# A graph network's message arrays merged into one, and its zeroing moved from the record pass to the counting of edges

## The edit

The three arrays `messages_first` (3,328 bytes a row: terms, then the embedding), `messages` (2,304 bytes) and `messages_back` (2,400 bytes) become one array, `messages`, of 72,192 rows of 864 float32 (3,456 bytes): first the 256 float32 of the embedding, then up to 1,200 bfloat16 of terms. All expansions and the backward layer scatter into it; those without embedding store with an element offset behind it. The array is zeroed in 423 transfers of 128 x 1,152 float32 on SyncE's queue in the counting stage, after the zeroing of the records and before the stores of the source windows; the counting stage's end waits for them. The zeroing pieces in the record pass are gone, from SyncE's queue and from ScalarE's.

```diff
--- before.py
+++ after.py
@@ -89,8 +89,9 @@
 
     SENT = 2 * B + 1
     ROW = B * 3 * D
-    ROW0 = ROW + 2 * B * G
     ROW1 = B * 3 * MSG
+    UROW = B * G
+    LINE = ceil_div(UROW + ROW1 // 2, 32) * 32
     assert W % 2 == 0
     assert E == EC * P and EC == BT * K * R5 and EC % HB == 0 and REC == 56 and W <= P and K * W <= 512
     assert NBLK * B < BIG and NBLK * B / HS16 < 65504
@@ -110,9 +111,9 @@
         return [sem(f"{name}{g}") for g in range(n)]
 
     rec_dram = nc.dram_tensor("records", [NBLK * B, REC], F32).ap()
-    msg0_dram = nc.dram_tensor("messages_first", [NBLK, ROW0 // 2], F32).ap()
-    msg_dram = nc.dram_tensor("messages", [NBLK, ROW], BF16).ap()
-    back_dram = nc.dram_tensor("messages_back", [NBLK, ROW1], BF16).ap()
+    line_dram = nc.dram_tensor("messages", [NBLK, LINE], F32).ap()
+    terms_dram = line_dram.bitcast(BF16)[:, 2 * UROW:2 * UROW + ROW1]
+    msg_dram, back_dram = terms_dram[:, 0:ROW], terms_dram
     swin_dram = nc.dram_tensor("src_windows_of_edges", [ceil_div(EC, P) * P, P], BF16).ap()
     sent_dram = nc.dram_tensor("src_places_weights_and_blocks", [NBLK, SENT], F32).ap()
     srel_dram = nc.dram_tensor("src_places", [NG * B, P], BF16).ap()
@@ -166,10 +167,8 @@
 
 
         NBAT = BT * R5
-        zeroed = [d.rearrange("(p n) f -> p (n f)", p=P) for d in (msg0_dram, msg_dram, back_dram)]
-        PIECES = [(ceil_div(n, NBAT), n - (NBAT - 1) * ceil_div(n, NBAT)) for n in (NG * ROW0 // 2, NG * ROW, NG * ROW1)]
+        zeroed = line_dram.rearrange("(p n) f -> p (n f)", p=P)
         FZ = 1152
-        assert all(0 < min(n) and max(n) <= (FZ if k == 0 else 2 * FZ) for k, n in enumerate(PIECES))
         fill = scoped(early, "fill", [P, FZ], F32)
         with ExitStack() as s0:
             def tmp(name, shape, dt=F32):
@@ -225,6 +224,7 @@
             sent_slots = sent_dram.rearrange("(p n) f -> p (n f)", p=P)
             MANY, MORE = NS * REC // FZ, NS * REC % FZ
             MANY_SENT, MORE_SENT = NG * SENT // FZ, NG * SENT % FZ
+            MANY_LINE, MORE_LINE = NG * LINE // FZ, NG * LINE % FZ
             SOON = MANY // 5
             with nc.Block() as block:
                 @block.vector
@@ -411,6 +411,10 @@
                         sp.dma_start(sent_slots[:, bass.ds(n * FZ, FZ)], fill[:, :]).then_inc(s_fill, 16)
                     if MORE_SENT:
                         sp.dma_start(sent_slots[:, MANY_SENT * FZ:NG * SENT], fill[:, 0:MORE_SENT]).then_inc(s_fill, 16)
+                    with sp.Fori(0, MANY_LINE) as n:
+                        sp.dma_start(zeroed[:, bass.ds(n * FZ, FZ)], fill[:, :]).then_inc(s_fill, 16)
+                    if MORE_LINE:
+                        sp.dma_start(zeroed[:, MANY_LINE * FZ:NG * LINE], fill[:, 0:MORE_LINE]).then_inc(s_fill, 16)
 
                     for t in range(NWT):
                         m = min(P, EC - t * P)
@@ -494,7 +498,8 @@
                     sp.wait_ge(v, mark["shift turned"])
                     sp.dma_start(delta_dram, shift_t[0:W, :]).then_inc(s_out, 16)
                     sp.wait_ge(s_out, 16 * 6)
-                    sp.wait_ge(s_fill, 16 * (MANY + (MORE > 0) + MANY_SENT + (MORE_SENT > 0)))
+                    sp.wait_ge(s_fill, 16 * (MANY + (MORE > 0) + MANY_SENT + (MORE_SENT > 0) +
+                                           MANY_LINE + (MORE_LINE > 0)))
 
                 @block.tensor
                 def _(pe):
@@ -552,15 +556,7 @@
             attr = edge_attr.rearrange("(p n) f -> p n f", p=P)
             swin_rows = swin_dram.rearrange("(a n) p -> a (n p)", a=1)
             table = ps_c[0:W, 0:W]
-            s_zero = sem("s1_first_zeroed")
-
-            def piece(i, first, g, k):
-
-                many, begin = PIECES[k]
-                of = fill[:, :] if k == 0 else fill[:, :].bitcast(BF16)
-                if first and g == 0:
-                    return zeroed[k][:, 0:begin], of[:, 0:begin]
-                return zeroed[k][:, bass.ds(i * (R5 * many) + ((g - 1) * many + begin), many)], of[:, 0:many]
+
             AHEAD = 2
 
             def batches(engine, step):
@@ -603,13 +599,11 @@
 
                     def step(i, first, g, last):
                         attrs(i, first, g)
-                        sp.dma_start(*piece(i, first, g, 0)).then_inc(s_zero, 16)
                         later(windows_of, i, first, g, last, AHEAD)
 
                     for g in range(AHEAD):
                         windows_of(0, True, g)
                     batches(sp, step)
-                    sp.wait_ge(s_zero, 16 * NBAT)
 
                 @block.scalar
                 def _(act):
@@ -640,15 +634,12 @@
                         later(place_high, i, first, g, last, 1)
                         silu(i, first, g)
                         later(attributes, i, first, g, last, 1)
-                        for k in (1, 2):
-                            act.dma_start(*piece(i, first, g, k)).then_inc(s_back, 16)
                         later(fields, i, first, g, last, 1)
                     place_high(0, True, 0)
                     fields(0, True, 0)
                     act.wait_ge(s_one, 1)
                     attributes(0, True, 0)
                     batches(act, step)
-                    act.wait_ge(s_back, 2 * 16 * NBAT)
 
                 @block.vector
                 def _(dve):
@@ -812,7 +803,7 @@
         idx = sb("idx", [P, NG], I32)
         idx_d = sb("idx_d", [P, NG], I32)
         slot_rows = rec_dram.rearrange("(g p k) f -> p g (k f)", p=P, k=B)
-        u_view = msg0_dram.rearrange("(g p) f -> p g f", p=P)[:, :, ROW // 2:ROW0 // 2]
+        u_view = line_dram.rearrange("(g p) f -> p g f", p=P)[:, :, 0:UROW]
         srel_row = srel_dram.rearrange("(a n) p -> a (n p)", a=1)
         drel_row = drel_dram.rearrange("(a n) p -> a (n p)", a=1)
 
@@ -1149,10 +1140,10 @@
             c.step(dve.tensor_tensor(rest, rest, to[:, :, 1, :], ALU.subtract))
             c.step(dve.tensor_copy(to[:, :, 2, :], rest))
 
-        def expand(table, width, weighted, to_dram):
+        def expand(table, width, weighted):
 
             extra = width - D
-            length = to_dram.shape[1]
+            length = UROW + ROW // 2 if extra else ROW
             per = 2 if weighted else 1
             UC = 2 * CH // per
             UT = UC * RC
@@ -1212,8 +1203,8 @@
                         return (u - d) // UC % RC, (u - d) % UC
 
                     def terms(c, n, j):
-                        of = stage[:, c, n, 0:ROW // (2 if extra else 1)]
-                        return (of.bitcast(BF16) if extra else of).rearrange(
+                        of = stage[:, c, n, UROW:length].bitcast(BF16) if extra else stage[:, c, n, :]
+                        return of.rearrange(
                             "p (a k j f) -> p a k j f", a=2, j=3, f=D)[:, :, :, j, :]
 
                     @block.tensor
@@ -1346,7 +1337,7 @@
                             u = c * UC + n
                             act.wait_ge(x_times, i * UT + (bw + u + 1))
                             if extra:
-                                act.copy(stage[:, c, n, ROW // 2:length].rearrange(
+                                act.copy(stage[:, c, n, 0:UROW].rearrange(
                                             "p (a k f) -> p a k f", a=2, f=extra),
                                          rows_of(u, D, width)).then_inc(x_extra, 1)
                             act.copy(terms(c, n, 0), left(u)).then_inc(x_first, 1)
@@ -1379,6 +1370,7 @@
                     @block.gpsimd
                     def _(pool):
                         last_block = pool.to_reg(NBLK - 1)
+                        lines = line_dram if extra else line_dram.bitcast(BF16)
 
                         def turn(i, first):
                             for c in range(RC):
@@ -1390,8 +1382,8 @@
                                         lone_wait(pool, x_out[q], i * (UT // 2) + (bo + (c + 1) * (UC // 2)))
                                 for g in range(CH):
                                     pool.indirect_dma_start(
-                                        to_dram, bass.IndirectOffsetOnAxis(ap=row_d[:, c, g:g + 1], axis=0),
-                                        stage[:, c, g, :], None,
+                                        lines, bass.IndirectOffsetOnAxis(ap=row_d[:, c, g:g + 1], axis=0),
+                                        stage[:, c, g, :], None, element_offset=0 if extra else 2 * UROW,
                                         bounds_check=last_block, oob_is_err=False).then_inc(x_st[c], 16)
                         turns(pool, TURNS, turn)
                         for c in range(RC):
@@ -1413,11 +1405,10 @@
             bc = e * RC * TURNS
             ba = bc * CH
             bl = e * TURNS * 16
-            wide = of_dram.dtype == F32
             in_order = of_dram.rearrange("(g p) f -> p g f", p=P)
             acc_flat = acc[:, :, :].rearrange("p w f -> p (w f)")
             with ExitStack() as s:
```

(17 more changed lines are left out.)

## The program it belongs to

```python
edge_index = jnp.stack([src, dst])                      # 400,000 edges, 12,500 nodes, 48 features
h = jnp.maximum(_layernorm(x), 0.0)
x = x + _L0_gnn_ref(h, w, b, src, dst, edge_weight)     # relu(segment_sum(weight * (h @ w)[src], dst) + b)
h = jnp.maximum(_layernorm(x), 0.0)
x = x + _L1_gnn_ref(h, edge_index, edge_attr, ...)      # gated messages from dst, summed by src
h = jnp.maximum(_layernorm(x), 0.0)
x = x + _L2_gnn_ref(h, edge_weight, edge_index)         # two weighted propagations, averaged
h = jnp.maximum(_layernorm(x), 0.0)
x = x + _L3_gnn_ref(h, edge_index, weight, bias)        # three propagations of a Chebyshev convolution

# _L1_gnn_ref
gate = silu(edge_attr @ W1.T + b1) @ W2.T + b2          # edge_attr: 400,000 x 40
gate = gate + sum(emb[atom_z[src]] * (emb[atom_z[dst]] @ adaptW.T), -1)
msg = gate * h[dst] * (cw * mj)[:, None]
agg = segment_sum(msg, src, num_segments=N)
```

## Baseline

| | us |
|---|---|
| median of 3 runs | 19,537.91 (19,533.38 to 19,606.9) |
| the profiled execution's own time | 19,580.66 |
| span of its profile | 19,578.9 |
| busy: TensorE matmul / weight load | 11,865.4 / 9,562.1 |
| busy: VectorE / ScalarE / GpSimd | 12,126.6 / 7,708.5 / 7,907.0 |

### One profiled run, no edit

The page is one execution under the profiler, slowest core; times in us unless marked ns, Lnnn a source line. Parts: engine busy times, 40 slices in busy tenths (PEclk is TensorE's granted clock), DMA queues, the critical chain, the costliest instruction groups (busy, mean ns, idle before and its releaser), DMA issues. The chain is left out here.

```text
span 19578.9 us, 602322 instructions
## 1 busy us (share of the span) xinstructions
PE 11865.4 (61%) x196858; PEld 9562.1 (49%) x198692; DVE 12126.6 (62%) x26117; ACT 7708.5 (39%) x21623; POOL 7907.0 (40%) x7745
## 2 busy tenths in 40 slices
PE   5666666666660046676776656666675676666667
PEld 4444444444440035564544544555464464455457
DVE  8444444444442246678997776676676666666665
ACT  0111111111111225574445644654473374365355
POOL 0555555555556634401332045225405603622630
PEclk8666666666665569998888989998995596587578
DMA  7444444444445547777998777787697888878876
GB/s 297 155 154 153 152 153 154 152 153 154 153 153 152 146 135 282 260 264 273 340 331 236 267 246 261 238 272 261 214 304 260 282 277 278 298 260 279 298 253 212
DMA packets 2039793, 4485.12 MB, mean 229 GB/s; under 512 B 383650, under 2 KB 820608, under 8 KB 2038902
## 3 DMA queue, kind: packets, MB, share of 16 engines
q1 hardware_dynamic: 1422358, 3108.06, 50.6%
q0 software_dynamic: 437168, 1034.15, 13.9%
q10 hardware_dynamic: 180144, 341.27, 4.7%
HBM read 2732.28 MB, written 2060.98 MB: 245 GB/s over the span
## 5 line engine op out<-in xcount | busy, mean ns | idle before, releaser
L1392 POOL DMA_INDIRECT messages<-exp_stage,exp_block_rows x2820 | 3002.5, 1065 | 5297.8 <-ACT exp_stage L1373 2384.1
L797 POOL DMA_INDIRECT records<-rec,row_i x3125 | 3145.5, 1007 | 2794.3 <-DVE rec L706 1937.3
L1535 PE MATMUL sum_sums<-sum_slots,sum_onehot 128*128 128x48 bf16 (+1 forms) x94752 | 2726.7, 183 | 969.7 <-DVE h L1461 753.7
L1535 PEld LDWEIGHTS sum_sums<-sum_slots,sum_onehot 128*128 128x128 bf16 x94752 | 2568.2, 96 | 1165.8 <-issue 1136.4
L1258 PE MATMUL exp_rows<-tab,h 128*128 x13536 | 1848.2, 314 | 1211.2 <-issue 575.4
L1252 PE MATMUL exp_rows<-tab,h 128*128 x40608 | 1726.2, 194 | 1060.6 <-DVE exp_times L1302 422.0
L1492 ACT ACTIVATE sum_onehot<-iota_b,sum_late_places 128x128 bf16<-128x128 bf16 x5922 | 1945.1, 391 | 800.0 <-PE sum_sums L1535 748.1
L1258 PEld LDWEIGHTS exp_rows<-tab,h 128*128 128x128 bf16 x13536 | 1390.0, 136 | 1669.1 <-issue 1663.6
L693 DVE TENSOR_TENSOR rank<-ps_l,by_d 128x490 f32<-128x490 f32 x625 | 415.0, 664 | 2380.7 <-remote 2287.5
L1252 PEld LDWEIGHTS exp_rows<-tab,h 128*128 128x128 bf16 x40608 | 1580.6, 100 | 497.0 <-issue 289.1
L1373 ACT CAST exp_stage<-exp_rows 128x576 bf16<-128x576 f32 x1692 | 1071.8, 639 | 1786.2 <-PE exp_rows L1258 1453.3
(11 more groups left out here) (302 smaller groups left out, 23301.4 us busy)
## 6 DMA issues: line engine op xcount, KB each, us to landing
exp_places<-src_places SPq DMA_DIRECT2D x1692, 512.0 KB
sum_slots<-messages SPq DMA_DIRECT2D x1410, 576.0 KB, 5.3
messages_first<-fill SPq DMA_DIRECT2D x624, 375.5 KB
sum_slots<-messages_back SPq DMA_DIRECT2D x282, 600.0 KB, 5.3
messages_back<-fill ACTq DMA_DIRECT2D x624, 270.8 KB
sum_slots<-messages_first SPq DMA_DIRECT2D x282, 576.0 KB, 5.5
messages<-fill ACTq DMA_DIRECT2D x624, 260.0 KB
l_places<-dst_places SPq DMA_DIRECT2D x282, 512.0 KB
```

Source lines behind the costliest of these rows:

```text
L797: pool.indirect_dma_start(rec_dram, bass.IndirectOffsetOnAxis(ap=row_i[:, g, k:k + 1], axis=0), rec[:, g, k, :], None).then_inc(put[g], 16)
L1392: pool.indirect_dma_start(to_dram, bass.IndirectOffsetOnAxis(ap=row_d[:, c, g:g + 1], axis=0), stage[:, c, g, :], None, bounds_check=last_ ...
L1535: last = pe.matmul(sums[:, c % RS, g, 0:width], onehot[:, c % RS, g * B + k, :], of[:, n * width:(n + 1) * width], start=n == 0, stop=n == ...
```

## Forecast, written ahead of the run

The prediction took GpSimd's 1,316 us wait in the record pass as the most to regain: +580 us exposed zeroing - 1,150 us returned = -570 us, giving 18,970 us, range 18,750 to 20,120.

## Timing with the edit

New time over old: 1.0287, so slower.

The changed kernel takes 20,119.38 us (median; 20,111.11 to 20,178.2), the kernel before 19,545.96 us in the same comparison: a ratio of 1.0287 (95% interval 1.0271 to 1.0303), some 573 us slower.

What follows compares the result with a forecast made beforehand.

Steps and rivals of the forecast that it cites:

- The later propagation stages: Stages after the record pass: as many bytes read and written as before, in rows further apart, put at nothing.
- The exposed zeroing: Counting stage, SyncE's queue: 249 MB need 658 us, about 80 us hidden, so about 580 us exposed; called nearly certain.
- the window stores would stand behind the zeros: SyncE's queue in the counting stage: stores of the windows queue behind the zeroing, helping expose about 580 us.
- the return from the record pass: Record pass: without 579 MB of zeroing, 1,150 of GpSimd's 1,316 us wait for VectorE's gated records comes back.
- The other reading named in the prediction: Record pass: dribbles come from indirect stores or the loop, pass length stays, about 20,100 us; chance of slower 0.39.
- instruction supply: Record pass: one possible source of TensorE's dribbles, held up by zeroing writes; most of GpSimd's wait would then go.

## Looking back

### Why the prediction was wrong

The main cause of the outcome: the changed kernel zeroes 249 MB in front of the record pass, most of it while nothing else can run (from 460 to 960 us no compute engine has an instruction). That starts the pass 537 us later (at 1,017.1 us instead of 480.5), and the pass, freed of 579 MB of zeroing, gives nothing back: 5,441 us before, 5,498 after. With the merged array kept and its zeroing put back into the pass, the kernel took 19,562 us against 19,527 of the kernel before, so the place of the zeroing makes nearly all of the 573 us, and the merging of the arrays next to none. The later propagation stages, which the prediction put at nothing, agree within 7 us each.

- **The exposed zeroing was right, and a little too large.** The prediction put 580 us, from 658 us of transfer at the 379 GB/s seen in the kernel's first 250 us, less 80 us hidden under counting. Alone on the queues the zeroing ran at 419 GB/s, which makes 595 us of 249 MB; the shift was 537, so 58 us were hidden. The Trainium skill's page "DMA: Bandwidth & Descriptors", section "Where 436 GB/s comes from", gives 435 GB/s as the ceiling of the SBUF ports, and says that between device memory and SBUF the memory side, about 358 GB/s, binds. The trace stays under the first and runs above the second: 419 GB/s at a DMA share of 1.02. The prediction also said rightly that the window stores would stand behind the zeros: one of ScalarE's waits for such a store lasted 535.4 us.

- **The step that failed is the return from the record pass.** TensorE's weight loads come in dribbles, a few at a time, in gaps that the profile calls "issue" because no wait it shows ends in them. The prediction's sum took these dribbles for the work of the zeroing writes, and let 1,150 of the 1,316 us go that GpSimd waits for VectorE's records. The pass became 57 us longer. It took 5,441, 5,489 and 5,498 us with 579, 249 and 0 MB zeroed in it, at DMA shares of 0.48, 0.29 and 0.18, so less of that traffic does not shorten it.

- **What sets the pass is GpSimd's indirect stores.** They come mostly in runs of ten, the five of each of two batches, 1.27 us apart, and while a run lasts most of TensorE's completions reach VectorE and ScalarE late, while the updates of VectorE and ScalarE themselves are on time. In the changed kernel 330 of 625 batches had the matmuls that find the edges' places signalled over 3 us late, by 6.8 us in the mean, and the signal came within 2.5 us of the end of a store, in 311 of the 330 more than 0.5 us behind it, which is the pause after a run (inside a run the gaps are 0.3 us). With three stores in a batch the pass took 4,144 us and 308 completions were late, by 4.5 us; with one, 2,649 us and none, and VectorE was busy 99% of the time. Of that last step a part is the clock, granted at 1.00 of 2.4 GHz with one store and at 0.63 in the mean, between the levels of 1.2 and 2.4 GHz, with five. So the 1,316 us that GpSimd waited were a wait for a chain that its own stores had held up: not a loss that less zeroing could return.

- **It is not their bytes.** With rows of 32 bytes instead of 224 the pass still took 5,415 us, in a run on another chip, and one store took GpSimd 0.99 us in the mean, as in the changed kernel. Whether it is the number of stores or of the rows that they write, 128 each, no run separates. The Trainium skill's page "DMA: Bandwidth & Descriptors", section "SWDGE vs HWDGE vs iDMA", says that DMAs from GpSimd have their descriptors computed and written by GpSimd's own cores, a pair for each operation; a length of store that does not depend on the bytes agrees with that. Why TensorE's completions wait meanwhile is not shown by any run here.

- **The other reading named in the prediction, that the dribbles come from the indirect stores or from the loop itself, was the right one in its first half**, with its time of about 20,100 us. The loop was not it: TensorE's instructions and loop were the same with one store in a batch, and its loads for the places then waited 13 us on "issue" in 2,500 us instead of some 900 us in the pass. Nor was it instruction supply: from 1,100 to 6,400 us of the changed kernel the instruction queues moved one packet (line below). The Trainium skill's page "Runtime: NRT & Kernel Launch", section "Instruction fetch mechanics", says that a taken branch to a target outside the pages at hand stalls an engine for instructions; in this pass such stalls are not what costs.

```profile
q8 instruction: 1, 0.02, 0.0%
```

- **The profile before already spoke against the zeroing.** In the first 250 us DMA was busy 0.93 of the time with zeroing of the same kind, and VectorE was busy 222.8 of 250 us; the prediction did not weigh this. The propagations say less. In the `expand` stages, with no zeroing but with GpSimd's indirect stores, one group of TensorE's 13,536 loads waited 1,664 us on "issue"; in the `collect` stages, which have no such stores, 94,752 loads waited 1,136 us of it too. Waits of the kernel before, 7,300 to 19,500 us:

```profile
PEld exp_rows L1258 <- issue: 1663.6, 1729, 70.1
PEld sum_sums L1535 <- issue: 1136.4, 1764, 4.0
```

- **Open:** the pass was 57 us longer without zeroing and 48 us longer with the smaller zeroing, against the kernel before. It is 1%, from one trace each, and nothing here tells its cause.

### What to carry to other kernels

Background transfers in a stage whose DMA queues are half idle can be free; before moving them, ask whether the stage's length follows them at all, and compare stages that have the one suspect and not the other. Work put on a queue in front of a small store that the next stage needs is exposed to the last byte, so count its whole transfer time, less only what still runs beside it. An engine that waits for a chain may be what holds the chain up: here fewer indirect stores (in kernels that leave records out), rather than fewer bytes or less traffic, shortened the pass.

### What the runs showed of the hardware

A run of GpSimd's indirect stores (128 rows each, 0.96 us, one every 1.27 us) held back TensorE's semaphore updates, in one case from 3,022.3 to 3,031.5 us, and let its weight loads through only one to three at a time, 0.7 to 1.4 us apart; in the changed kernel 330 of 625 batches had such an update over 3 us late, each within 2.5 us of a store's end. The updates of VectorE and ScalarE in the same runs came on time (1,574 and 370 seen, none over 0.01 us late). With a pause behind nearly every single store, in the kernel with one store a batch, none of 625 completions was late. Zeroing from SBUF alone on the queues ran at 419 GB/s for 500 us.
